# Routing between attention and mixture of experts: small steps moved to GpSimd and ScalarE, expert tiles ahead of the last counts, other classes

**Profiler page.** The page is one execution under the profiler, slowest core; times in us unless marked ns, Lnnn a source line. Parts: engine busy times, 40 slices in busy tenths (PEclk is TensorE's granted clock), DMA queues, the critical chain, the costliest instruction groups (busy, mean ns, idle before and its releaser), DMA issues.

```text
span 857.4 us, 16960 instructions
## 1 busy us (share of the span) xinstructions
PE 793.6 (93%) x4738; PEld 384.1 (45%) x4738; DVE 599.0 (70%) x1267; ACT 421.4 (49%) x634; POOL 222.0 (26%) x396
## 2 busy tenths in 40 slices
PE   6999989999999999999999999978887699999990
PEld 2555634344444444443444344425766344444440
DVE  3759868888888888888888888803888454112666
ACT  0322246665766567666766666655443132323331
POOL 3334221222122212321231222111443200005461
PEclk9999969999999999999999999979999699999996
DMA  9655221220232023302320330003787465458995
GB/s 330 229 131 123 92 68 24 55 54 19 36 53 53 2 52 53 51 3 53 53 44 10 53 53 1 1 26 128 257 306 276 163 209 159 125 146 223 284 247 179
DMA packets 54392, 94.76 MB, mean 111 GB/s; under 512 B 9168, under 2 KB 21968, under 8 KB 54352
## 3 DMA queue, kind: packets, MB, share of 16 engines
q1 hardware_dynamic: 42720, 67.28, 30.1%
q0 software_dynamic: 6016, 16.78, 6.9%
q10 hardware_dynamic: 5616, 10.23, 3.2%
HBM read 59.00 MB, written 32.77 MB: 107 GB/s over the span
## 4 chain that ended last, share of the span: by engine, by line
PE 75%; DVE 14%; issue 5%; ACT 2%; DVEq 1%; DMA 1%; POOL 0%; POOLq 0%; SPq 0%; ACTq 0%
PE ot L1388 17%; PE st L1372 15%; PE sm L1349 15%; PE st L1500 11%; PE st L1303 5%; PE sm L1347 4%; DVE stat L1027 2%; PE sm L1360 2%; PE ot L1303 2%; PE st L1492 1%; PE st L1453 1%; DVE z L1054 1%; DVE early L1253 1%; DVEq L1240 1%; DVE pmax L970 1%
## 5 line engine op out<-in xcount | busy, mean ns | idle before, releaser
L970 DVE TENSOR_REDUCE pmax<-sm 128x1 f32<-128x512 f32 (+3 forms) x432 | 268.7, 667 | 55.0 <-PE sm L1349 54.6
L812 ACT ACTIVATE arena<-st 128x1024 f32<-128x1024 f32 (+2 forms) x288 | 240.0, 881 | 90.4 <-PE st L1372 85.2
L1349 PE MATMUL sm<-k_ring,arena 96*128 96x512 bf16 (+3 forms) x768 | 207.6, 330 | 0.0
L1372 PE MATMUL st<-arena,k_ring 99*128 99x512 bf16 (+3 forms) x768 | 185.3, 330 | 4.4 <-ACT arena L812 4.0
L1500 PE MATMUL st<-arena,early 128*128 x312 | 143.9, 605 | 5.1 <-ACT early L890 4.4
L1388 PE MATMUL ot<-arena,v_ring 128*32 128x512 f32 (+2 forms) x1152 | 130.0, 543 | 1.7 <-ACT o_sb L804 1.7
L706 POOL TENSOR_SCALAR_AFFINE_SELECT arena<-arena 128x512 f32<-128x512 f32 x96 | 60.3, 635 | 234.9 <-ACT arena L812 234.8
L968 DVE TENSOR_REDUCE nmax<-sm 128x1 f32<-128x384 f32 (+3 forms) x176 | 101.8, 636 | 8.1 <-PE sm L1349 4.8
L1349 PEld LDWEIGHTS sm<-k_ring,arena 96*128 96x128 bf16 x768 | 72.7, 98 | 74.5 <-DVE pmax L970 30.0
L1372 PEld LDWEIGHTS st<-arena,k_ring 99*128 99x128 bf16 x768 | 64.2, 98 | 71.0 <-issue 28.1
L812 ACT ACTIVATE early<-st 128x256 f32<-128x256 f32 (+1 forms) x96 | 55.8, 605 | 73.7 <-PE st L1372 73.7
(11 more groups left out here) (180 smaller groups left out, 692.8 us busy)
## 6 DMA issues: line engine op xcount, KB each, us to landing
attn<-routed SPq DMA_DIRECT2D x39, 256.0 KB, 3.1
experts_out<-early ACTq DMA_DIRECT2D x39, 256.0 KB, 3.4
arena<-we SPq DMA_DIRECT2D x8, 1024.0 KB, 7.3
arena<-q_parts SPq DMA_DIRECT2D x16, 384.0 KB, 4.6
attn<-xT SPq DMA_DIRECT2D x4, 1024.0 KB, 9.5
arena<-q_parts SPq DMA_DIRECT2D x16, 256.0 KB, 4.5
x_res<-x SPq DMA_DIRECT2D x16, 256.0 KB, 3.8
q_parts<-early SPq DMA_DIRECT2D x24, 128.0 KB, 2.1
```

What stands on the lines that cost most here:

```text
L812: nc.scalar.activation(probs_at[s % NPROB][:, 2 * hp:2 * hp + 2, 0:w], st[:, 2 * hp:2 * hp + 2, 0:w], ACT.Exp, scale=SCALE).then_inc(exp_d ...
L970: return nc.vector.tensor_reduce(dst, src, AX.X, ALU.max)
L1349: ins = nc.tensor.matmul(sm[:, par, col:col + w], q_ring[0:ROWS, r, q_col(h, qt * P):q_col(h, qt * P) + P], k_ring[0:ROWS, r, k0:k0 + w], ...
L1372: ins = nc.tensor.matmul(st[:, h, 0:CH - c0], k_ring[0:MROW + 3, r, kb * P:(kb + 1) * P], q_ring[0:MROW + 3, r, q_col(h, half * CH) + c0:q ...
```

**Timings so far.**

| | us |
|---|---|
| time, median of 3 (852.96 to 859.33) | 854.07 |
| profiled execution, its time | 859.15 |
| its span | 857.4 |
| PE busy | 793.6 (93%) |
| DVE busy | 599.0 (70%) |
| ACT busy | 421.4 (49%) |
| POOL busy | 222.0 (26%) |

**Computes.**

```python
# x: 2 x 1024 tokens, 512 wide; 32 query heads, 8 key/value heads of 16; 8 experts, 2 for each token
def _layernorm(x, axis=-1, eps=1e-05): ...
def _L0_attn_ref(x, Wq, Wk, Wv, Wo): ...            # causal attention with rope, out @ Wo
def _L0_ffn_ref(x, W_gate, b_gate, W_e, b_e):
    logits = x @ W_gate + b_gate
    _, top_idx = jax.lax.top_k(logits, TOP_K)       # TOP_K = 2
    y_all = jax.nn.relu(jnp.einsum('bsd,edh->bseh', x, W_e) + b_e)
    y = jnp.take_along_axis(y_all, top_idx[..., None], axis=2)
    return y.mean(axis=2)
x = L0_attn_x
x = _layernorm(x + _L0_attn_ref(x, ...), axis=-1)
x = _layernorm(x + _L0_ffn_ref(x, ...), axis=-1)
```

**Patch.** GpSimd makes the shift of the normalisation (`shift_row`) and the running counts (`count_on`) between its scatters, which come two tiles later. ScalarE rounds the positions (`whole_pos`) and normalises a row one tile later. VectorE works out a tile's position one tile after its choice (`place_tile`) and compares the index without a cast. TensorE projects a tile in one go and counts behind it; expert tiles 0 and 1 are placed around the last two counts, and the transposes go to other banks. The tables have fewer stops, and a bias now stands ahead of a table piece. The classes end at token tiles 8, 13, 15, 16 in place of 8, 12, 14, 16.

```diff
-BOUND = [QT, QT + 4, QT + 6, T // P]
+BOUND = [QT, QT + 5, QT + 7, T // P]
...
-        topf = sb("topf", [P, 8], F32)
-        hot = sb("hot", [P, 2, E], F32)
+        hot = sb("hot", [P, 2, 2, E], F32)
...
+        turned_bank = [ot[:, :], st[:, 1]]
...
+            def shift_row(t, par):
+                pool.wait_ge(rstd_ready, t + 1)
+                if t >= 2:
+                    pool.wait_ge(x1_ready, t - 1)
+                settle()
+                pool.tensor_scalar(zshift[:, par:par + 1], mv[:, par, 0:1], rstd[:, par, 1:2], -1.0,
+                                   ALU.mult, ALU.mult).then_inc(shift_ready, 1)
+
+            def count_on(t, par):
+                pool.wait_ge(chosen_ready, t + 1)
+                if t:
+                    pool.wait_ge(rank_ready, t)
+                    pool.wait_ge(sofar_ready, t)
+                settle()
+                pool.tensor_tensor(sofar[:, 1 - par], sofar[:, par], chosen[:, par], ALU.add).then_inc(sofar_ready, 1)
+                if t + 1 in BOUND:
+                    pool.wait_ge(sofar_ready, t + 1)
+                    settle()
+                    pool.tensor_copy(seen[:, BOUND.index(t + 1)], sofar[:, 1 - par]).then_inc(seen_kept, 1)
...
             for t in range(NT):
-                pool.wait_ge(x1_ready, t + 1 + 2)
+                shift_row(t, t % 2)
+                count_on(t, t % 2)
+                if t >= 2:
+                    send_rows(t - 2)
+            send_rows(NT - 2)
+            send_rows(NT - 1)
...
+            def whole_pos(t):
+                act.wait_ge(posf_ready, t + 1)
+                nc.scalar.activation(pos[:, t], posf[:, t], ACT.Copy).then_inc(pos_ready, 1)
...
                 std(t, t % 2)
-                normed_row(t, t % 2)
+                if t:
+                    normed_row(t - 1, (t - 1) % 2)
+                if t >= 2:
+                    whole_pos(t - 2)
+            turn_tile(0, 0)
+            normed_row(NT - 1, 1)
...
             act.wait_ge(tab_ready, 1)
-            turn_tile(0, 0)
             for k in range(TILES):
+                if k == 1:
+                    whole_pos(NT - 2)
+                    whole_pos(NT - 1)
...
-            def scale_tile(t, par):
+            def route_tile(t, par):
                 dve.wait_ge(std_ready, t + 1)
                 nc.vector.reciprocal(rstd[:, par, 1:2], rstd[:, par, 0:1]).then_inc(rstd_ready, 1)
-                dve.wait_ge(rstd_ready, t + 1)
-                nc.vector.scalar_tensor_tensor(zshift[:, par:par + 1], mv[:, par, 0:1], -1.0, rstd[:, par, 1:2], ALU.mult, ALU.mult
-                                               ).then_inc(shift_ready, 1)
...
-                n = own_step(nc.vector.tensor_copy(topf[:, :], topi[:, :]))
+                n = own_step(nc.vector.tensor_tensor(hot[:, par], eidx[:, :, :],
+                                                     topi[:, 0:2].unsqueeze(2).to_broadcast([P, 2, E]), ALU.is_equal))
...
-                own_step(nc.vector.tensor_tensor(sofar[:, 1 - par], sofar[:, par], chosen[:, par], ALU.add))
+                nc.vector.tensor_tensor(chosen[:, par], hot[:, par, 0], hot[:, par, 1], ALU.add).then_inc(chosen_ready, 1)
+
+            def place_tile(t, par):
                 dve.wait_ge(rank_ready, t + 1)
...
-                n = own_step(nc.vector.tensor_reduce(posf[:, t], hrank[:, :, :], AX.X, ALU.add))
-                dve.wait_ge(own3, n)
-                nc.vector.tensor_copy(pos[:, t], posf[:, t]).then_inc(pos_ready, 1)
+                nc.vector.tensor_reduce(posf[:, t], hrank[:, :, :], AX.X, ALU.add).then_inc(posf_ready, 1)
...
# early_tables: one stop less, and the count of begun tiles behind tab_ready;
# late_tables: the stops ahead of and behind running_sum, behind doff and behind past are gone
...
             norm_tile(0, 0)
-            scale_tile(0, 0)
-            for t in range(NT):
-                if t + 1 < NT:
-                    norm_tile(t + 1, (t + 1) % 2)
+            for t in range(NT - 1):
+                norm_tile(t + 1, (t + 1) % 2)
+                if t:
+                    place_tile(t - 1, (t - 1) % 2)
                 route_tile(t, t % 2)
-                if t + 1 < NT:
-                    scale_tile(t + 1, (t + 1) % 2)
-                if t + 1 in BOUND:
-                    keep_seen(BOUND.index(t + 1))
                 if t >= QT:
                     next(first, None)
+            route_tile(NT - 1, 1)
             for _ in first:
                 pass
             dve.wait_ge(we_loaded, 16 * (E + E // 2))
+            add_bias(0, 0)
+            place_tile(NT - 2, 0)
+            place_tile(NT - 1, 1)
...
-            for k in range(TILES):
+            for k in range(1, TILES):
+                add_bias(k, k % 2)
                 next(second, None)
-                add_bias(k, k % 2)
...
             def tile(t, par):
                 if t + 2 < NT:
                     turn_attn(t + 2, par)
-                project(t + 1, 1 - par, (0, 1, 2))
+                project(t + 1, 1 - par)
+                if t == QT + 1:
+                    count_all(0, 1)
                 if t:
                     count_before(t - 1, 1 - par)
-                if t == QT + 1:
-                    count_all(0, 1)
-                project(t + 1, 1 - par, (3,))
...
-            count_before(NT - 2, 0)
...
             pe.wait_ge(tab_ready, 1)
+            turn_tile(0, 0)
             pe.wait_ge(z_done, NT + 2)
-            turn_tile(0, 0)
-            count_before(NT - 1, 1)
             turn_tile(1, 1)
             expert(0, 0)
-            pe.wait_ge(pos_ready, NT)
+            count_before(NT - 2, 0)
+            turn_tile(2, 0)
+            count_before(NT - 1, 1)
+            expert(1, 1)
             count_all(1, NCL)
-            for k in range(1, TILES):
+            for k in range(2, TILES):
```

More of the change, by code:

```diff
@@ L406, in layer @@
         gate_kept = sem("gate_kept")
+        posf_ready = sem("posf_ready")
         shift_ready = sem("shift_ready")
+        sofar_ready = sem("sofar_ready")
         glogit_ready = sem("glogit_ready")
@@ L724, in _, with send_rows @@
             unit(UNITS - 1, PLAN_LAST, False)
-            for t in range(NT):
-                pool.wait_ge(x1_ready, t + 1 + 2)
+            def shift_row(t, par):
[16 more added lines that the diff above has]
+                    pool.tensor_copy(seen[:, BOUND.index(t + 1)], sofar[:, 1 - par]).then_inc(seen_kept, 1)
+            def send_rows(t):
+                pool.wait_ge(x1_ready, t + 1)
                 pool.wait_ge(pos_ready, t + 1)
@@ L733, in _ @@
                                             x1_all[:, t * D:(t + 1) * D], None).then_inc(sent[t // QT], 16)
+            for t in range(NT):
+                shift_row(t, t % 2)
[4 more added lines that the diff above has]
+            send_rows(NT - 1)
             def add_rows(t, done):
@@ L847, in _ @@
             unit(UNITS - 1, LAST_OT, False)
-            act.sem_inc(x1_ready, 2)
             def turn_attn(t):
@@ L864, in normed_row, with turn_tile @@
                                      scale=rstd[:, par, 1:2]).then_inc(x1_ready, 1)
+            def whole_pos(t):
+                act.wait_ge(posf_ready, t + 1)
+                nc.scalar.activation(pos[:, t], posf[:, t], ACT.Copy).then_inc(pos_ready, 1)
+            def turn_tile(k, par):
+                act.wait_ge(xsT_ready, k + 1 + 2)
+                if k >= 2:
+                    act.wait_ge(e_ready, k + 1)
+                nc.scalar.activation(xs_T[:, par].rearrange("p k n -> p (k n)"), turned_bank[par], ACT.Copy).then_inc(xsT_kept, 1)
+            act.sem_inc(xsT_ready, 2)
             turn_attn(0)
@@ L876, in _ @@
                 std(t, t % 2)
-                normed_row(t, t % 2)
-            act.sem_inc(xsT_ready, 2)
+                if t:
[4 more added lines that the diff above has]
+            normed_row(NT - 1, 1)
             act.sem_inc(e_ready, 2)
@@ L885, in _ @@
                 act.sem_inc(y_sent[p], 16)
[L887 to L890, removed]
             def send_tile(k, par):
@@ L1052, in norm_tile @@
                 dve.wait_ge(xr_loaded[par], (t // 2) * 16 + 16)
-                dve.wait_ge(x1_ready, t + 1)
+                if t >= 2:
+                    dve.wait_ge(x1_ready, t - 1)
                 nc.vector.tensor_tensor(z[:, par].rearrange("p (a n) -> p a n", a=2), halves[:, :, 0:D // 2],
@@ L1059, in norm_tile @@
                 own += 1
-            def scale_tile(t, par):
+            def route_tile(t, par):
                 dve.wait_ge(std_ready, t + 1)
                 nc.vector.reciprocal(rstd[:, par, 1:2], rstd[:, par, 0:1]).then_inc(rstd_ready, 1)
-                dve.wait_ge(rstd_ready, t + 1)
-                nc.vector.scalar_tensor_tensor(zshift[:, par:par + 1], mv[:, par, 0:1], -1.0, rstd[:, par, 1:2], ALU.mult, ALU.mult
-                                               ).then_inc(shift_ready, 1)
-            def route_tile(t, par):
-                dve.wait_ge(std_ready, t + 1)
```

(72 more changed lines are left out.)

**After the run.** The edit saved 1.4% of the run time.

The changed kernel takes 843.83 us (median of 4, 842.92 to 844.71), the kernel before 855.57 us (4 runs, 852.96 to 859.33): a ratio of 0.9858, 95% interval 0.983 to 0.9885, 11.7 us less.

What follows compares the result with a forecast made beforehand. The prediction took routing to be bound by a loop through TensorE and VectorE, with idle time at the change of stage. Routing 7, change of stage 6 and end 1, tables cancelling: 854 - 7 - 6 - 1 = 840 us, range 833 to 849.

Steps and rivals of the forecast that it cites:

- four terms of the sum: Routing 7 us saved, change of stage 6 us saved, tables 1 us lost and 1 us won back, end 1 us saved.
- Routing, said 7 us: Routing stage: shorter loop between TensorE and VectorE, mean tile 4.7 us against 5.21, saves about 7 us.
- TensorE's floor: Routing stage: TensorE alone, without its wait for the choice, would need 4.25 us a tile.
- VectorE with the tables: Routing stage: with the tables still on VectorE, a tile takes 4.7 us as the mean.
- The estimate of 0.8 us taken off VectorE's tile: Routing stage: moving five small steps and the wait for the rank off VectorE shortens its tile by about 0.8 us.
- The DMA engines, 74% busy: Routing stage: DMA load of 74% taken as the reason to ask no more than about 7 us.
- The change of stage, said 6 us: Last residual sum to third expert tile: expert tile 0 ahead of the last two counts saves 6 us of 20.6.
- the 14 to 15 us of the forecast: Change of stage: expected time from the last residual sum to the third expert tile, 20.6 us before.
- the way in which the forecast feared a slower kernel: Routing: GpSimd's small steps, queued with its scatters, become the new loop, giving 868 us; slower given 0.06.
- The tables in fewer pieces: Expert stage: pieces hold VectorE about 5 us, costing 1 us; 1 us returns for a 1.2 us stop at expert tile 8.
- The charge of 1 us for the longer pieces: Expert stage: 1 us lost because a table piece can hold VectorE longer than one expert tile.
- The end, said 1 us: After the last expert: two gathers in place of four save about 2.5 us, 1.5 us lost to later second-class gathers.

**Why the prediction was right in sum and wrong in its parts.**

Forecast were 840 us from 854, 14 us less, with a range of 833 to 849; measured were 843.83 us, 11.7 us less in medians. The direction and the range held. None of the four terms of the sum came out at its size: the routing brought 5 us more and the end 1 us more than forecast, the change of stage 4 us and the tables 2 us less. That these misses nearly cancel is luck. (z is the residual sum of a token tile; expert tiles are numbered from 0.)

**The main cause of the 1.4% is the routing loop, and it needed both halves of the change.** In the kernel before, a tile went round through two engines: VectorE chose the experts, TensorE counted and did the last quarter of the projection, and only then VectorE could take the next z. First to last z took 77.5 us. With the whole projection ahead of the count, and nothing else changed, it took 75.8 us and the kernel 854.6 us: VectorE alone then needed 4.60 us a tile. With everything changed but the projection still split, it took 75.4 us and the kernel 853.6 us: the loop was still closed, at 4.98 us a tile. With both it takes 65.4 us and the kernel 843.8 us. Each half alone is worth about 2 us of the stage, and the two together 12.2 us. Which of the steps taken off VectorE counts most was not tried.

**Routing, said 7 us, measured 12.2.** The forecast saw TensorE wait 0.61 us for the choice, and VectorE come behind the last quarter of the projection. That holds up to the ninth z. Behind it, where VectorE makes the tables too, VectorE alone held the pace in the kernel before: TensorE waited up to 1.53 us a tile for it, and the whole projection alone changed these seven tiles by 0.02 us (37.85 to 37.83). With VectorE relieved and the projection still split they took 35.3 us, and with both 31.4. So the split became a limit there only once VectorE was relieved. Two sizes were off as well. TensorE's floor was taken as the old pace less its wait, 4.86 - 0.61 = 4.25 us; it is 4.03 us, since a projection in one piece takes 3.67 us where its two pieces took 2.80 and 1.12. And VectorE with the tables was taken at 4.7 us on average; the pace was 4.36 us over the last eleven tiles. The estimate of 0.8 us taken off VectorE's tile was close: it worked 4.60 us a tile in the run with the whole projection alone, and 3.70 after (4.03 less a wait of 0.33). The DMA engines, 74% busy in this stage before, were a reason to forecast no more; they were 84% busy in it after, so 74% was no limit.

**The change of stage, said 6 us, measured 2.3.** The step that failed was that expert tile 0 would start once its rows were transposed. It waited 3.9 us longer, for the first increment of a semaphore that ScalarE gives without any work. The increment stood behind a normalised row, that row behind a shift on GpSimd, and the shift behind two scatters of 1.03 and 0.97 us. With these increments put ahead of the routing, the tile started 4.2 us behind the last z in place of 8.0, expert tile 2 came 14.3 us behind it, within the 14 to 15 us of the forecast, and the kernel took 840.5 us. The Trainium skill, "PSUM — Partial Sum Buffer", section "Engine vs sequencer instructions", says that the queues of ScalarE, VectorE and GpSimd are strictly first in, first out; the trace agrees, as the increment released TensorE at 663.31, right behind the issue of the waiting row at 662.97. So the way in which the forecast feared a slower kernel, small steps of GpSimd queued with its scatters, did exist, at this one place; inside the loop it shows as waits of about 0.4 us in some tiles (the z at 611.85 waited 0.38 us for a row whose shift came behind a scatter).

**The tables in fewer pieces, said to cost 1 us and to win as much back at expert tile 8.** From expert tile 2 to 27 the change lost 2.1 us net: three stops of 0.9 to 1.2 us came in between expert tiles 2 and 6, and the one at expert tile 8, about 1.1 us, went. What the forecast left out is what the old pieces would now cost. With the old stops put back the kernel took 853.6 us, 9.7 us more: the tables were then complete 13 us later, the load of the tenth tile waited for them, TensorE was idle for 7.6 us, and the next tile ran at a mean clock of 0.65. Without the fewer pieces nearly the whole gain of the routing would have been lost again; the likely reason is that the expert tiles now start ahead of the counts that the tables need. The charge of 1 us for the longer pieces was near: between expert tiles 2 and 6 the stops were 3.2 us with them and 2.4 us without. By the trace two of the three stops, 2.0 us, follow biases of VectorE that stood behind table pieces. The other, 1.2 us, was in no term of the forecast: it ends with the load of the sixth tile, which goes out at 678.10, behind two writes of padding issued from 675.29, which wait for the late counts; it grew to 1.7 us with the shorter pieces. That the padding is its cause was not tried.

**The end, said 1 us, measured 2.1, and not settled.** Two gathers in place of four follow the last expert, as forecast. With the old classes put back, the end moved by 0.4 us against the last store and the whole last stretch by 1.5 us in one execution, less than the runs of one kernel spread (1.8 us).

**What to carry to other kernels.**

A loop through two engines has two sides, and cutting one shows next to nothing while the other is nearly as long: measure what each engine needs alone (here 4.03 us for TensorE and 4.60 for VectorE, against a pace of 4.86) before either cut is judged by itself. When work is moved ahead of something, follow what still waits for it: the tables' old stops, a loss of about 1.1 us before, cost 9.7 us once the expert tiles started earlier. First increments of semaphores that need no work belong at the head of a queue, since in the middle of it they wait for all that stands before them (3.3 us of this kernel's time).

**What the runs showed of the hardware.**

TensorE's clock fell in the change of stage, and a shorter wait ahead of expert tile 0 did not save it. The granted clock went from 1.00 to 0.50, its lower level, at about 657.4 us. From 653.3, the end of the last projection, to there TensorE had done one token tile's count and the transposes of two expert tiles, with no break above 1.1 us; the wait of 6.15 us ahead of expert tile 0 had only just begun. With that wait cut to 1.56 us the clock fell earlier, at about 656.6, after one count and the transposes of one expert tile, with no break above 1.3 us. Expert tile 0 ran at about 0.50 for its first 4.2 us in both, 5.84 and 5.71 us in all, and the next tile at 1.00. The small steps on GpSimd took 0.27 us (128x1) and 0.20 us (128x8), 0.11 and 0.04 us more than VectorE for the same two; what cost time was their place in the queue, not their length.
